# Building a graph's adjacency rows on TensorE: one 128-row product for two nodes, or one 64-row tile for each node

## The chip, the cores and the metric

One core of one Trainium2 chip runs the whole program. The metric is device microseconds of one execution, from the first to the last instruction on the core and what little lies around it; the median of several executions is compared. The program computes in float32.

## What is computed

A graph has 6,250 nodes with 128 features each and 200,000 edges, sorted by their destination `dst`. Two blocks follow each other. The first is a two-layer network in which each node `src` receives the weighted mean of its neighbours `x[dst]`; the second is a relational layer that gathers `h[src]` for each edge. Cut to what matters here:

```python
def _weighted_neighbor_mean(x, src, dst, w):
    msgs = x[dst] * w[:, None]
    agg = jax.ops.segment_sum(msgs, src, num_segments=num_nodes)
    wsum = jax.ops.segment_sum(w, src, num_segments=num_nodes)
    return agg / jnp.maximum(wsum, EPS_WSUM)[:, None]
# twice: h = relu(concatenate([x, neigh], axis=1) @ W.T + b), with the same edges
x = _layernorm(x + _L0_gnn_ref(x, edge_index, edge_weight, ...))
x = _layernorm(x + _L1_gnn_ref(x, src, dst, edge_type_32, edge_weight1, ...))
```

Since both layers of the first block use the same edges and weights, the sum over edges is a product with one dense matrix: the weighted adjacency, with a row for each `dst` and a column for each `src` (6,272 by 6,272 with padding).

## The kernel before, in words

The program has four stages one after another. The **preparation** (to about 60 us) loads the edge lists, finds where each node's edges begin, and stores an "edge record" of three numbers for each edge to HBM. The **adjacency stage** (60 to 1005 us) builds the matrix row by row and stores it to HBM. The **two layers** (1011 to about 2130 us) read it back twice and multiply. The **relational layer** (the rest) gathers rows of the node table. The change touches the second half of the preparation and the adjacency stage alone.

A *window* is two consecutive nodes (`WIN = 2`), 3,136 windows in all. An edge with destination v and source s is turned into two numbers: a high key, (v minus the window's first node) times 49 plus s // 128, which lies in 0..97, and a low key, s % 128. If the window's edges lie on the 128 partitions, one matmul of a one-hot matrix of the high keys, weighted (128 x 98), with a one-hot matrix of the low keys (128 x 128) yields the two nodes' rows as a 98 x 128 block. The other edges that fall on the 128 partitions have keys outside 0..97 and hit no column.

The work comes in 25 blocks `k` of 128 windows, and in batches `n` of 16 windows (196 of them).

- **POOL** (L354 to L382): `rows_of(g)` gathers, by an indirect DMA for each block, 128 values of `dst` around each window's beginning (L359); `gather(k)` then gathers the 128 edge records from the window's first edge on (L367), one indirect DMA for each block. Three blocks are buffered, and `gather(k)` waits until block k-3 was transposed. `gather(0)` to `gather(2)` stand between `rows_of(1)` and `rows_of(2)` in POOL's queue.
- **VectorE** finds the offsets (`offsets_found`, L754 to L762: for each block one comparison with a sum, L758, each waited for, then three small operations for the group; groups 0 and 1 ahead of the stage, groups 2 and 3 in the middle of blocks 0 and 1), forms the keys (`keys`, L783), and for each batch (`batch(n)`, L795 to L807) compares 16 windows' high keys with the numbers 0..97 (`S1`, L800, 128 x 1568), low keys with 0..127 (`S2`, L802, 128 x 2048), and multiplies the last seven windows of `S1` with the edge weights (L806, 128 x 686). `batch(n)` waits until batch n-2 was multiplied, since there are two slots. `places` (L789) is a small operation in each of the first 13 blocks, which reads PSUM.
- **ScalarE** copies the transposed keys out of PSUM (`copied`, L417; `tiles`, L424), weights the first nine windows of the batch (`weighted`, L432, 128 x 98 each), and evicts the products (L449): four windows are one bank, 98 x 512. It issues the weightings of batch n+1 between the evictions of batch n.
- **TensorE** transposes the keys (L543) and, for 13 blocks, other edge lists (L554), and multiplies (L572). Four windows are a group (`GROUP = 4`) that fills one of five banks; group g waits until group g-5 was evicted. A float32 matmul shows as two MATMUL rows, each with a weight load (PEld).
- **SP** stores each batch when its four groups are evicted (L311, 784 KB), from one of three buffers `ST`.

```python
def batch(n):
    if n >= 2:
        dve.wait_ge(s_bmm, (n - 1) * BATCH // GROUP)
    ...
    nc.vector.tensor_tensor(S1[:, half, :], iota[:, 0:M1]..., each(K1T, n)..., ALU.is_equal)   # L800
    nc.vector.tensor_tensor(S2[:, half, :], iota[:]..., each(K2T, n)..., ALU.is_equal)         # L802
    nc.vector.tensor_tensor(S1[:, rest, :], S1[:, rest, :], each(WWT, n)[:, BY_ACT:, :]..., ALU.mult)   # L806
```

Of the kernel before, what the change touches and what calls it, by code (L numbers as in the profile page):

```python
# [5 lines left out]
P = 128  # L6
# [6 lines left out]
HI = NPAD // P  # L13
# [10 lines left out]
M1 = WIN * HI  # L24
WBLK = -(-NWIN // P)
GROUP = 4
BATCH = 16
RING1 = 32
BY_ACT = 9
# [38 lines left out]
def regular(nc, flag, x, src, dst, etype, w, w1, lin1, b1, lin2, b2, Wrel, wcomp, brel, out):  # L68
    with ExitStack() as ctx:
# [23 lines left out]
        vwin = sb("vwin", [P, 3, WBLK])  # L93
        cnt = sb("cnt", [P, 4, WBLK])
        idx1 = sb("idx1", [P, WBLK], I32)
        idx2 = sb("idx2", [P, WBLK], I32)
# [13 lines left out]
        def cut(at, n):  # L110
# [5 lines left out]
        S1 = cut(3136, RING1 * M1).rearrange("p (r m) -> p r m", m=M1)  # L116
        S2 = cut(6272, RING1 * P).rearrange("p (r c) -> p r c", c=P)
        ST = cut(10368, 3 * BATCH * P).rearrange("p (s r) -> p s r", s=3)
        NATD = cut(16512, TBLK * (P + 1)).rearrange("p (k c) -> p k c", c=P + 1)
        HEADS = cut(18192, TBLK * P)  # L120
        GR = cut(19856, 3 * 3 * P).rearrange("p (r c a) -> p r a c", r=3, a=3)
        GR_rows = cut(19856, 3 * 3 * P).rearrange("p (r c) -> p r c", r=3)
        KEY = cut(21008, 2 * P).rearrange("p (r c) -> p r c", r=2)
        HI_AT = cut(19856, TBLK * P)
# [4 lines left out]
        COUNTED = cut(21264, P)  # L129
# [3 lines left out]
        DG = ([cut(10368 + k * P, P) for k in range(11)] + [h1_flat[:, 4992 + k * P:5120 + k * P] for k in range(7)]  # L133
              + [cut(21392 + k * P, P) for k in range(7)])
# [52 lines left out]
        s_g = [sem(f"window_gathered{j}") for j in range(3)]  # L187
        s_keys = sem("keys_made")
# [77 lines left out]
        def _(sp):  # L266
# [23 lines left out]
            sp.dma_start(NATD2i[:, 0:12, :], blocks_of(dst, P, P)).then_inc(s_nat2, 16)  # L290
            sp.dma_start(NATD2i[0:TAIL - 1, 12, :], tiles_of(dst, P + 12 * P * P, TAIL - 1, P)).then_inc(s_nat2, 16)
            sp.dma_start(NATD2i[TAIL - 1:TAIL, 12, 0:HALF_TILE], tiles_of(dst, WHOLE * P, 1, HALF_TILE)).then_inc(s_nat2, 16)
# [16 lines left out]
            for n in range(NWIN // BATCH):  # L309
                sp.wait_ge(s_ev, (BATCH // GROUP) * (n + 1))  # L310
                sp.dma_start(A_d[n * BATCH:(n + 1) * BATCH].rearrange("w q c -> q w c"),  # L311
                             ST[0:M1, n % 3, :].rearrange("p (w c) -> p w c", c=P)).then_inc(s_st[n % 3], 16)

            for j in range(3):
                sp.wait_ge(s_st[j], 16 * len(range(j, NWIN // BATCH, 3)))
# [23 lines left out]
        def _(pool):  # L339
# [51 lines left out]
        def _(act):  # L391
# [18 lines left out]
            nc.scalar.activation(WT_sb[:].rearrange("p a b -> p (a b)"), bank(4), ACT.Copy).then_inc(s_wtc, 1)  # L410
# [15 lines left out]
            def weighted(n, q):  # L426
# [8 lines left out]
            for q in range(BATCH // GROUP):  # L435
                weighted(0, q)
            for k in range(WBLK):
                if k + 1 < WBLK:
                    copied(k + 1)
                per = windows_in(k) // GROUP  # L440
                for i in range(per):
                    g = k * P // GROUP + i
                    n = g // (BATCH // GROUP)
                    if n + 1 < NWIN // BATCH:
                        weighted(n + 1, g % (BATCH // GROUP))
                    act.wait_ge(s_bmm, g + 1)
                    if g % (BATCH // GROUP) == 0 and n >= 3:
                        act.wait_ge(s_st[n % 3], 16 * (n // 3))
                    nc.scalar.activation(ST[0:M1, n % 3, (g % 4) * 512:(g % 4) * 512 + 512], bank(g % 5)[0:M1, :], ACT.Copy).then_inc(s_ev, 1)  # L449
                    if i == 8 and k < TBLK:  # L450
# [71 lines left out]
        def _(pe):  # L522
            pe.wait_ge(s_const, 2)
            pe.wait_ge(s_ident, 2)
            for k in range(TBLK):
                pe.wait_ge(s_diag, k + 1)
                nc.tensor.matmul(bank(k // 4, P, k % 4 * P), ones[:], DIAG[:, k, :], start=True, stop=True).then_inc(s_heads, 1)
            pe.wait_ge(s_bad, 1)
            nc.tensor.matmul(bank(5, 1), ones[:], bad[:, 3:4], start=True, stop=True).then_inc(s_badsum, 1)
            pe.wait_ge(s_small, N_SMALL)  # L530
            for j in range(4):
                last = nc.tensor.transpose(bank(4, P, j * P), wtmp[:, j, :], ident[:])
# [1588 lines left out]
```

## Time and profile before

| what | value |
|---|---|
| median of 3 runs | 4294.9 us (4291.47 to 4296.08) |
| the profiled execution's own time | 4291.64 us |
| its span, first to last instruction | 4289.8 us |
| busy share of the span | PE 74%, DVE 50%, POOL 47%, ACT 30% |
| mean granted TensorE clock | 0.827 of full speed |

PE is TensorE's matmuls, PEld its weight loads, DVE VectorE, ACT ScalarE, POOL GpSimd, SP the engine that issues most DMAs. L802 is line 802 of the kernel. The *chain of waits* is the work that ended last, followed back from the last instruction; its rows give a start, a length and what it was, and the length of a step counts until the next step begins. In the *timeline* a row gives start, length, engine, line, operands, how many instructions were merged into it, and in brackets how long the engine sat idle before and what ended that. The shares of the whole span are averages over four stages with different limits, so a change in one stage has to be read in that stage.

### The profile page before, as it was taken

To read this page: it belongs to the slowest core of one execution; us is meant where nothing else is said; L and a number is where in the kernel's file an instruction comes from. 1 tells how busy PE (TensorE), PEld (TensorE's weight loads), DVE (VectorE), ACT (ScalarE), POOL (GpSimd) and SP (SyncE) were. 2 spreads that over 40 slices of the span, in tenths; PEclk is the share of its full clock that TensorE was granted. 3 is DMA by queue.
4 is the path that set the end of the run, shared out by engine and by line. 5 is a ranking of instruction groups with operands and counts; after the bars stand their busy time and mean duration, and the time that the engine had idled before them with its cause. 6 is when DMAs were issued, how large, how long until landed. Compare 5 with 4: busy or idle time off the path is not lost.

```text
span 4289.8 us, 45790 instructions
## 1 busy us (share of the span) xinstructions
PE 3195.8 (74%) x15623; PEld 2373.5 (55%) x15623; DVE 2143.5 (50%) x3672; ACT 1266.2 (30%) x3392; POOL 2005.2 (47%) x1634
## 2 busy tenths in 40 slices
PE   4888888888999999999966556656655665565562
PEld 3777777775544445544445555555545555554551
DVE  8999999996666661100132332333333333333325
ACT  6999999993000000000011111111111111111111
POOL 5156674800000000000037777777777777777770
PEclk7999999999999999999976666666666666667665
DMA  6666666667877887888841222212122112121221
GB/s 189 171 173 176 177 172 176 171 171 244 287 251 249 264 291 247 265 293 283 269 123 52 52 52 52 53 53 53 52 53 52 52 52 52 52 53 52 53 52 38
DMA packets 448478, 602.93 MB, mean 141 GB/s; under 512 B 36109, under 2 KB 369843, under 8 KB 448243
## 3 DMA queue, kind: packets, MB, share of 16 engines
q1 hardware_dynamic: 395667, 490.50, 37.0%
q0 software_dynamic: 52576, 109.42, 9.8%
q8 instruction: 132, 2.16, 0.2%
q14 instruction: 103, 0.84, 0.1%
HBM read 432.82 MB, written 166.96 MB: 140 GB/s over the span
## 4 chain that ended last, share of the span: by engine, by line
PE 33%; POOL 29%; DVE 23%; issue 11%; DMA 2%; ACT 1%; another core or an unknown queue 0%; DVEq 0%; POOLq 0%; SPq 0%; ACTq 0%
POOL arena L387 29%; PE PS L633 24%; DVE arena L802 9%; DVE arena L800 8%; PE PS L680 4%; DVE arena L806 4%; PE PS L672 2%; DMA arena<-x_table,rec 2%; PE PS L610 1%; PE PS L608 1%; PE PS L572 0%; DVE arena L740 0%; PE PS L609 0%; ACT arena L499 0%; DVE bn L854 0%
## 5 line engine op out<-in xcount | busy, mean ns | idle before, releaser
L387 POOL DMA_INDIRECT arena<-x_table,rec x1568 | 1511.6, 964 | 1834.8 <-DMA x_table<-X 1357.2
L672 PE MATMUL PS<-arena 128*128 128x128 f32 x3136 | 624.5, 362 | 756.5 <-DMA arena<-x_table,rec 743.2
L672 PEld LDWEIGHTS PS<-arena 128*128 128x128 f32 x3136 | 554.2, 263 | 812.8 <-issue 770.0
L572 PE MATMUL PS<-arena 128*98 128x128 f32 x6272 | 779.6, 278 | 159.4 <-issue 92.3
L572 PEld LDWEIGHTS PS<-arena 128*98 128x98 f32 x6272 | 705.2, 166 | 231.0 <-issue 127.3
L499 ACT ACTIVATE arena<-PS 128x512 f32<-128x512 f32 x392 | 234.1, 597 | 1702.2 <-PE PS L672 1702.2
L916 DVE TENSOR_TENSOR arena<-PS,rec 128x128 f32<-128x128 f32 x98 | 28.6, 292 | 1140.0 <-PE PS L661 1140.0
L367 POOL DMA_INDIRECT arena<-edge_records,idx x25 | 438.8, 17553 | 315.1 <-PE PS L543 298.4
L432 ACT ACTIVATE arena<-arena 128x98 f32<-128x98 f32 x1764 | 554.5, 373 | 64.3 <-DVE arena L800 62.0
L633 PE MATMUL PS<-arena,X 128*128 128x512 f32 (+1 forms) x1274 | 522.8, 569 | 11.0 <-DMA arena<-adjacency 11.0
L633 PE MATMUL PS<-arena,H 128*128 128x512 f32 (+1 forms) x1274 | 519.2, 568 | 0.0
L680 PE MATMUL PS<-arena,Wr 128*128 128x256 f32 x1568 | 478.7, 471 | 26.3 <-ACT arena L499 26.3
L449 ACT ACTIVATE arena<-PS 98x512 f32<-98x512 f32 x784 | 459.0, 586 | 0.9 <-PE PS L572 0.9
L802 DVE TENSOR_TENSOR arena<-iota,H 128x2048 f32<-128x2048 f32 x196 | 456.5, 2329 | 0.0
L680 PEld LDWEIGHTS PS<-arena,Wr 128*128 128x128 f32 x1568 | 373.0, 245 | 118.9 <-ACT arena L499 52.5
L888 DVE TENSOR_TENSOR arena<-arena 128x1536 f32<-128x1536 f32 (+1 forms) x192 | 343.9, 1791 | 145.9 <-DMA arena<-adjacency 141.2
L633 PEld LDWEIGHTS PS<-arena,X 128*128 128x128 f32 x1274 | 241.8, 191 | 280.5 <-issue 232.6
L633 PEld LDWEIGHTS PS<-arena,H 128*128 128x128 f32 x1274 | 241.2, 190 | 271.0 <-issue 232.5
L935 DVE TENSOR_TENSOR XT<-XT,PS 128x16 f32 x1568 | 268.6, 171 | 227.5 <-PE PS L680 29.7
L800 DVE TENSOR_TENSOR arena<-iota,H 128x1568 f32<-128x1568 f32 x196 | 358.4, 1828 | 1.5 <-PE PS L572 1.4
L923 DVE TENSOR_TENSOR arena<-arena 128x512 f32<-128x512 f32 x392 | 247.4, 693 | 3.6 <-DVE arena L916 0.3
L849 DVE TENSOR_TENSOR arena<-PS,arena 128x512 f32<-128x512 f32 (+1 forms) x26 | 16.8, 659 | 418.5 <-PE PS L633 354.7
(127 smaller groups left out, 1451.7 us busy)
## 6 DMA issues: line engine op xcount, KB each, us to landing
arena<-adjacency SPq DMA_DIRECT2D x294, 768.0 KB, 4.2
adjacency<-arena SPq DMA_DIRECT2D x196, 784.0 KB
arena<-adjacency SPq DMA_DIRECT2D x98, 832.0 KB, 4.4
arena<-x_table,rec POOLq DMA_INDIRECT x1568, 2.5
x_table<-X SPq DMA_DIRECT2D x10, 256.0 KB, 4.0
edge_records<-H SPq DMA_DIRECT2D x1, 2304.0 KB
out<-X SPq DMA_DIRECT2D x9, 256.0 KB
arena<-in_dst SPq DMA_DIRECT2D x1, 774.0 KB
```

Source lines behind the costliest of these rows:

```text
L367: pool.indirect_dma_start(GR_rows[:, k % 3, :], None, rec_d, bass.IndirectOffsetOnAxis(ap=idx2[:, k:k + 1], axis=0)).then_inc(s_g[k % 3], 16)
L387: pool.indirect_dma_start(G[:, t % 32, :], None, x1_d, bass.IndirectOffsetOnAxis(ap=SRC[:, t:t + 1], axis=0)).then_inc(s_gath[q % 8], 16)
L432: nc.scalar.activation(S1[:, r, :], S1[:, r, :], ACT.Copy, scale=WWT[:, v:v + 1]).then_inc(s_wa, 1)
L449: nc.scalar.activation(ST[0:M1, n % 3, (g % 4) * 512:(g % 4) * 512 + 512], bank(g % 5)[0:M1, :], ACT.Copy).then_inc(s_ev, 1)
L572: last = nc.tensor.matmul(bank(g % 5, P, j * P)[0:M1, :], S1[:, r, :], S2[:, r, :], start=True, stop=True)
L633: last = nc.tensor.matmul(bank(bank0 + c, nb * P), (X, H1)[l][:, k, :], AB[n % 4][:, off:off + nb * P], start=(k == 0), stop=(k == NBLK - 1))
L672: last = nc.tensor.matmul(bank(q, P, i * P), G[:, t % 32, :], C[s % 2][:, 4 * q + i, :, :].rearrange("p b j -> p (b j)"), start=True, stop ...
L680: last = nc.tensor.matmul(bank(4 + s % 2, RING * SPAN), Wr[:, b, :], UB[s % 2][:, b, :, :].rearrange("p t j -> p (t j)"), start=(b == 0), ...
L800: nc.vector.tensor_tensor(S1[:, half, :], iota[:, 0:M1].unsqueeze(1).to_broadcast([P, BATCH, M1]), each(K1T, n).to_broadcast([P, BATCH, M1 ...
L802: nc.vector.tensor_tensor(S2[:, half, :], iota[:].unsqueeze(1).to_broadcast([P, BATCH, P]), each(K2T, n).to_broadcast([P, BATCH, P]), ALU. ...
L888: nc.vector.tensor_tensor(ACC[p % 2][:, 0:width], ACC[p % 2][:, 0:width], AB[n % 4][:, 0:width], ALU.add).then_inc(s_acc, 1)
L935: nc.vector.tensor_tensor(a, a, bank(4 + s % 2, SPAN, i * SPAN), ALU.add).then_inc(s_add, 1)
```

## The change

Each node gets 64 partitions of its own. The edge records are gathered twice for each block (64 records from the first node's beginning, 64 from the second's), side by side, so that the transposition puts the first node's edges on partitions 0 to 63 and the second's on 64 to 127. The high key is then compared with 49 numbers: 0..48 on the lower half, 49..97 on the upper (`hi_of`). `S1` has 49 columns for each window in place of 98. Each window takes two matmuls with 64 rows and 49 columns, one on either half of the array; the second node of window t-1 is issued behind the first node of window t, and the two write different banks. The numbers are put into PSUM bank 4 once, by a product with the identity, and VectorE compares from there. Eight windows are a group of two banks; an eviction reads 113 partitions and 1,024 columns. There are three slots in place of two, ScalarE weights seven windows in place of nine, and each batch is stored by two DMAs. The offsets take two comparisons of 192 values for each block in place of one of 128.

```diff
-GROUP = 4
+SIDE = P // 2
+EVICTED = SIDE + HI
+FETCH = P + SIDE
+GROUP = 8
-RING1 = 32
-BY_ACT = 9
+SLOTS = 3
+BY_ACT = 7
...
             for n in range(NWIN // BATCH):
                 sp.wait_ge(s_ev, (BATCH // GROUP) * (n + 1))
-                sp.dma_start(A_d[n * BATCH:(n + 1) * BATCH].rearrange("w q c -> q w c"),
-                             ST[0:M1, n % 3, :].rearrange("p (w c) -> p w c", c=P)).then_inc(s_st[n % 3], 16)
+                for d in range(WIN):
+                    sp.dma_start(A_d[n * BATCH:(n + 1) * BATCH, d * HI:(d + 1) * HI, :].rearrange("w q c -> q w c"),
+                                 ST[d * SIDE:d * SIDE + HI, n % 3, :].rearrange("p (w c) -> p w c", c=P)).then_inc(s_st[n % 3], 16)
...
-                pool.indirect_dma_start(GR_rows[:, k % 3, :], None, rec_d,
-                                        bass.IndirectOffsetOnAxis(ap=idx2[:, k:k + 1], axis=0)).then_inc(s_g[k % 3], 16)
+                for d in range(WIN):
+                    pool.indirect_dma_start(GR_rows[:, k % 3, d, :], None, rec_d,
+                                            bass.IndirectOffsetOnAxis(ap=idx2[:, d, k:k + 1], axis=0)).then_inc(s_g[k % 3], 16)
...
-                for i in range(BY_ACT * q // 4, BY_ACT * (q + 1) // 4):
-                    v, r = n * BATCH + i, n % 2 * BATCH + i
+                for i in (range(0, 4), range(4, BY_ACT))[q]:
+                    v, r = n * BATCH + i, n % SLOTS * BATCH + i
                     nc.scalar.activation(S1[:, r, :], S1[:, r, :], ACT.Copy, scale=WWT[:, v:v + 1]).then_inc(s_wa, 1)
...
+            def evicted(g):
+                n, q = divmod(g, BATCH // GROUP)
+                if q == 0 and n >= 3:
+                    act.wait_ge(s_st[n % 3], 32 * (n // 3))
+                act.wait_ge(s_bmm, g + 1)
+                nc.scalar.activation(ST[0:EVICTED, n % 3, q * GROUP * P:(q + 1) * GROUP * P].rearrange("p (j b c) -> p b j c", b=2, c=P),
+                                     PS[0:EVICTED, q * 1024:(q + 1) * 1024].rearrange("p (b j c) -> p b j c", b=2, c=P), ACT.Copy).then_inc(s_ev, 1)
...
+            pe.wait_ge(s_hi, 2)
+            nc.tensor.matmul(bank(4, P), ident[:], iota[:], start=True, stop=True)
+            nc.tensor.matmul(bank(4, HI, P), ident[:], hi_of[:], start=True, stop=True).then_inc(s_num, 1)
...
+            def node(t, d):
+                r = t // BATCH % SLOTS * BATCH + t % BATCH
+                part = slice(d * SIDE, (d + 1) * SIDE)
+                at = bank(t // GROUP % 2 * 2 + t % 2, P, t % GROUP // 2 * P)
+                return nc.tensor.matmul(at[d * SIDE:d * SIDE + HI, :], S1[part, r, :], S2[part, r, :], start=True, stop=True)
...
-                    pe.wait_ge(s_s2, n + 1)
-                    pe.wait_ge(s_wa, BY_ACT * n + min(GROUP * (q + 1), BY_ACT))
-                    if GROUP * (q + 1) > BY_ACT:
-                        pe.wait_ge(s_s1, n + 1)
-                    if g >= 5:
-                        pe.wait_ge(s_ev, g - 4)
+                    if q == 0:
+                        pe.wait_ge(s_s2, n + 1)
+                        pe.wait_ge(s_wa, BY_ACT * n + 4)
+                    if g >= 2:
+                        pe.wait_ge(s_ev, g - 1)
                     for j in range(GROUP):
-                        r = (g * GROUP + j) % RING1
-                        last = nc.tensor.matmul(bank(g % 5, P, j * P)[0:M1, :], S1[:, r, :], S2[:, r, :], start=True, stop=True)
-                    last.then_inc(s_bmm, 1)
+                        t = g * GROUP + j
+                        if q == 0 and j == 4:
+                            pe.wait_ge(s_wa, BY_ACT * (n + 1))
+                        if q == 0 and j == BY_ACT:
+                            pe.wait_ge(s_s1, n + 1)
+                        node(t, 0)
+                        if t:
+                            last = node(t - 1, 1)
+                        if t and j == 0:
+                            last.then_inc(s_bmm, 1)
...
+            dve.wait_ge(s_iota, 1)
+            nc.vector.tensor_copy(hi_of[0:SIDE, :], iota[0:SIDE, 0:HI]).then_inc(s_hi, 1)
+            nc.vector.tensor_scalar(hi_of[SIDE:P, :], iota[SIDE:P, 0:HI], float(HI), None, ALU.add).then_inc(s_hi, 1)
...
                 for k in ROW_GROUPS[g]:
-                    link(nc.vector.tensor_scalar(COUNTED, DG[k], vwin[:, 0, k:k + 1], None, ALU.is_lt, ALU.add,
-                                                 accum_out=cnt[:, 2, k:k + 1]))
+                    for d, v in enumerate((0, 3)):
+                        link(nc.vector.tensor_scalar(COUNTED, DG[k], vwin[:, v, k:k + 1], None, ALU.is_lt, ALU.add,
+                                                     accum_out=cnt[:, 2 + d, k:k + 1]))
...
-                if n >= 2:
-                    dve.wait_ge(s_bmm, (n - 1) * BATCH // GROUP)
-                half = slice(n % 2 * BATCH, (n % 2 + 1) * BATCH)
-                nc.vector.tensor_tensor(S1[:, half, :], iota[:, 0:M1].unsqueeze(1).to_broadcast([P, BATCH, M1]),
-                                        each(K1T, n).to_broadcast([P, BATCH, M1]), ALU.is_equal).then_inc(s_hot, 1)
-                nc.vector.tensor_tensor(S2[:, half, :], iota[:].unsqueeze(1).to_broadcast([P, BATCH, P]),
+                if n >= SLOTS:
+                    dve.wait_ge(s_bmm, (n - SLOTS + 1) * BATCH // GROUP)
+                slot = slice(n % SLOTS * BATCH, (n % SLOTS + 1) * BATCH)
+                nc.vector.tensor_tensor(S1[:, slot, :], bank(4, HI, P).unsqueeze(1).to_broadcast([P, BATCH, HI]),
+                                        each(K1T, n).to_broadcast([P, BATCH, HI]), ALU.is_equal).then_inc(s_hot, 1)
+                nc.vector.tensor_tensor(S2[:, slot, :], bank(4, P).unsqueeze(1).to_broadcast([P, BATCH, P]),
                                         each(K2T, n).to_broadcast([P, BATCH, P]), ALU.is_equal).then_inc(s_s2, 1)
```

Left out are the places of the buffers in SBUF, the check of the input's order (which now looks 64 edges ahead), four products that fill banks 0 to 3 once so that the evicted partitions 49 to 63 hold something, and the clamps of the offsets.

## Rows read from the trace of the kernel before

**Rows 1.** The page, part 4: the chain of waits, share of the span by line.
```profile
POOL arena L387 29%; PE PS L633 24%; DVE arena L802 9%; DVE arena L800 8%; PE PS L680 4%; DVE arena L806 4%; PE PS L672 2%; DMA arena<-x_table,rec 2%; PE PS L610 1%; PE PS L608 1%; PE PS L572 0%; DVE arena L740 0%; PE PS L609 0%; ACT arena L499 0%; DVE bn L854 0%
```

**Rows 2.** Busy time of the engines in the adjacency stage, 60 to 1001 us.
```profile
core 0: us, PE busy (x) PEld busy (x) DVE busy (x) ACT busy (x) POOL busy (x), PEclk, DMA share, GB/s
60.00:1001.00 941.00, 786.16 (x6366) 715.21 (x6367) 932.39 (x659) 881.35 (x2651) 471.97 (x32) 0.99 0.61 172
```

**Rows 3.** Groups of instructions by line and shape, 60 to 1001 us.
```profile
L572 PE MATMUL PS<-arena 128*98 128x128 f32 x6245 | 776.4, 278 | 159.0 <-issue 91.9 <-DVE arena L802 66.9
L432 ACT ACTIVATE arena<-arena 128x98 f32<-128x98 f32 x1761 | 553.6, 373 | 64.3 <-DVE arena L800 62.0
L802 DVE TENSOR_TENSOR arena<-iota,H 128x2048 f32<-128x2048 f32 x196 | 456.5, 2329 | 0.0
...
L783 DVE TENSOR_SCALAR arena<-arena,vwin 128x128 f32<-128x128 f32 x23 | 8.0, 346 | 6.5 <-DMA arena<-edge_records,idx 6.5
```

**Rows 4.** The chain of waits in order of time, inside the stage: start, length, what.
```profile
79.00 1.70 DVE arena L800
80.70 2.20 DVE arena L802
82.90 0.78 DVE arena L806
...
88.37 0.20 DVE rec L789
```

**Rows 5.** Timeline of ACT inside the stage.
```profile
300.13 0.59 ACT L449 ACTIVATE arena<-PS 98x512 f32<-98x512 f32 x1
300.61 0.44 ACT L417 ACTIVATE H<-PS 128x128 f32<-128x128 f32 x2
300.93 0.29 ACT L417 ACTIVATE arena<-PS 128x128 f32<-128x128 f32 x1
301.08 0.67 ACT L432 ACTIVATE arena<-arena 128x98 f32<-128x98 f32 x2
301.62 0.62 ACT L449 ACTIVATE arena<-PS 98x512 f32<-98x512 f32 x1
```

**Rows 6.** Timeline of PE (two batches in the stage) and PEld (relational layer).
```profile
106.35 3.66 PE L572 MATMUL PS<-arena 128*98 128x128 f32 x32
...
142.00 5.45 PE L572 MATMUL PS<-arena 128*98 128x128 f32 x32 [3.49 <-DVE arena L802]
...
2501.19 0.97 PEld L661 LDWEIGHTS PS<-wcd,arena 128*128 128x128 f32 x8
```

**Rows 7.** Timeline of PE in the two layers: 128 rows, then one row.
```profile
1221.65 0.39 PE L609 MATMUL PS<-WT_sb,arena 128*128 128x128 f32 x2
1221.97 0.48 PE L610 MATMUL PS<-bias,ones 1*128 1x128 f32 x2
```

**Rows 8.** Timeline of POOL: gathers of edge records.
```profile
46.81 0.95 POOL L367 DMA_INDIRECT arena<-edge_records,idx  x1 [0.30 <-issue]
...
299.67 24.04 POOL L367 DMA_INDIRECT arena<-edge_records,idx  x1 [13.88 <-issue]
...
526.81 90.34 POOL L367 DMA_INDIRECT arena<-edge_records,idx  x1 [13.52 <-PE PS L543]
```

**Rows 9.** The chain of waits in order of time, end of the preparation.
```profile
46.81 6.17 DMA arena<-edge_records,idx
...
55.21 0.37 DVE arena L758 x2
...
57.15 0.18 DVE cnt L760
...
59.88 0.15 DVE flag L823
```

**Rows 10.** The chain of waits in order of time, end of the stage.
```profile
998.22 2.21 DVE arena L802
...
1005.53 5.72 DMA adjacency<-arena
```

More of the change, by code:

```diff
@@ L92, in regular @@
         iota = sb("iota", [P, P])
-        vwin = sb("vwin", [P, 3, WBLK])
-        cnt = sb("cnt", [P, 4, WBLK])
+        vwin = sb("vwin", [P, 4, WBLK])
+        cnt = sb("cnt", [P, 6, WBLK])
         idx1 = sb("idx1", [P, WBLK], I32)
-        idx2 = sb("idx2", [P, WBLK], I32)
+        idx2 = sb("idx2", [P, 2, WBLK], I32)
+        hi_of = sb("hi_of", [P, HI])
         hc = sb("hc", [P, TBLK])
@@ L115, in regular @@
         WWT = cut(0, NWIN)
[L116 to L124, printed above, removed]
+        S1 = cut(3136, SLOTS * BATCH * HI).rearrange("p (r m) -> p r m", m=HI)
+        S2 = cut(5488, SLOTS * BATCH * P).rearrange("p (r c) -> p r c", c=P)
+        ST = cut(11632, 3 * BATCH * P).rearrange("p (s r) -> p s r", s=3)
+        NATD = cut(17776, TBLK * (P + 1)).rearrange("p (k c) -> p k c", c=P + 1)
+        HEADS = cut(19456, TBLK * P)
+        GR = cut(21120, 3 * 3 * P).rearrange("p (r c a) -> p r a c", r=3, a=3)
+        GR_rows = cut(21120, 3 * 3 * P).rearrange("p (r h c) -> p r h c", r=3, h=2)
+        KEY = cut(22272, 2 * P).rearrange("p (r c) -> p r c", r=2)
+        COUNTED = cut(22528, FETCH)
+        HI_AT = cut(21120, TBLK * P)
         NATW = cut(0, TBLK * P).rearrange("p (k c) -> p k c", c=P)
@@ L132, in regular @@
         REC_of = h1_flat[:, 0:3 * TBLK * P].rearrange("p (n a) -> p a n", a=3)
-        DG = ([cut(10368 + k * P, P) for k in range(11)] + [h1_flat[:, 4992 + k * P:5120 + k * P] for k in range(7)]
-              + [cut(21392 + k * P, P) for k in range(7)])
+        DG = ([cut(15232 + k * FETCH, FETCH) for k in range(11)] + [h1_flat[:, 4992 + k * FETCH:4992 + (k + 1) * FETCH] for k in range(6)]
+              + [XT[:, 5504 + k * FETCH:5504 + (k + 1) * FETCH] for k in range(4)] + [rec[:, j, TILES - FETCH:TILES] for j in range(4)])
         NATS, NATE, NATN = (XT[:, j * TBLK * P:(j + 1) * TBLK * P].rearrange("p (k c) -> p k c", c=P) for j in range(3))
@@ L187, in regular @@
         s_g = [sem(f"window_gathered{j}") for j in range(3)]
+        s_hi = sem("high_parts_numbered")
+        s_num = sem("numbers_spread")
         s_keys = sem("keys_made")
@@ L409, in _ @@
             act.wait_ge(s_wt, 1)
-            nc.scalar.activation(WT_sb[:].rearrange("p a b -> p (a b)"), bank(4), ACT.Copy).then_inc(s_wtc, 1)
+            nc.scalar.activation(WT_sb[:].rearrange("p a b -> p (a b)"), bank(7), ACT.Copy).then_inc(s_wtc, 1)
             def copied(k):
@@ L429, in weighted @@
                     act.wait_ge(s_hot, n + 1)
-                for i in range(BY_ACT * q // 4, BY_ACT * (q + 1) // 4):
-                    v, r = n * BATCH + i, n % 2 * BATCH + i
+                for i in (range(0, 4), range(4, BY_ACT))[q]:
+                    v, r = n * BATCH + i, n % SLOTS * BATCH + i
                     nc.scalar.activation(S1[:, r, :], S1[:, r, :], ACT.Copy, scale=WWT[:, v:v + 1]).then_inc(s_wa, 1)
+            def evicted(g):
[5 more added lines that the diff above has]
+                                     PS[0:EVICTED, q * 1024:(q + 1) * 1024].rearrange("p (b j c) -> p b j c", b=2, c=P), ACT.Copy).then_inc(s_ev, 1)
             copied(0)
-            for q in range(BATCH // GROUP):
-                weighted(0, q)
+            weighted(0, 0)
+            weighted(0, 1)
             for k in range(WBLK):
@@ L439, in _ @@
                     copied(k + 1)
-                per = windows_in(k) // GROUP
-                for i in range(per):
+                for i in range(windows_in(k) // GROUP):
                     g = k * P // GROUP + i
-                    n = g // (BATCH // GROUP)
+                    n, q = divmod(g, BATCH // GROUP)
                     if n + 1 < NWIN // BATCH:
[L445 to L450, printed above, removed]
+                        weighted(n + 1, q)
+                    evicted(g)
+                    if i == 4 and k < TBLK:
                         tiles(k)
@@ L530, in _ @@
             pe.wait_ge(s_small, N_SMALL)
+            pe.wait_ge(s_headc, 4)
+            for b in range(4):
+                nc.tensor.matmul(bank(b), ident[:], Wr[:, 0:4, :].rearrange("p a b -> p (a b)"), start=True, stop=True)
             for j in range(4):
-                last = nc.tensor.transpose(bank(4, P, j * P), wtmp[:, j, :], ident[:])
+                last = nc.tensor.transpose(bank(7, P, j * P), wtmp[:, j, :], ident[:])
             last.then_inc(s_wt, 1)
@@ L725, in _ @@
             link(nc.vector.tensor_scalar(vwin[:, 2, :], vwin[:, 0, :], float(HI), None, ALU.mult))
+            link(nc.vector.tensor_scalar(vwin[:, 3, :], vwin[:, 0, :], 1.0, None, ALU.add))
             nc.vector.tensor_scalar(vwin[:, 1, :], vwin[:, 0, :], -1.0, 0.5, ALU.mult, ALU.add).then_inc(s_win, 1)
```

32 lines of the change are left out of this document (17 added, 15 removed).

## The prediction

> **What bounds the kernel now.** I read the chain of waits first [rows 1]. Nearly a third of it is the relational layer's gather and a quarter the two layers' products; this change touches neither. The three VectorE lines of the adjacency stage (802, 800, 806) hold 9 + 8 + 4 = 21% of the span, while TensorE's line 572 holds none although it has thousands of matmuls. The stage view [rows 2] says the same: in 941 us VectorE is busy for 932, ScalarE for 881, TensorE for 786, and the DMA engines at 0.61. So VectorE sets the pace, and the reader should see how close the others follow: ScalarE has 6% left. The groups [rows 3] show who waits for whom: TensorE and ScalarE wait for lines 802 and 800, and VectorE waits for almost nothing, 6.5 us in all, for gathered edge records. Last I read the pace itself in the chain in order of time [rows 4]: 1.70 + 2.20 + 0.78 = 4.68 us for a batch of 16 windows, times 196 batches = 917 us.
>
> **VectorE's part.** From 1568 to 2048 elements the step grows by 0.50 us [rows 4], so 1.042 ns an element and 0.067 us for the instruction; line 806 fits (686 x 1.042 + 67 = 782 ns). S1 falls to 784 elements: 1.70 - 0.82 = 0.88. S2 keeps its 2.20. The weighting goes from 7 x 98 to 9 x 49 = 441 elements: 0.78 - 0.255 = 0.525. A batch comes to 3.61 us, 1.07 less; over 196 batches 210 us less.
>
> The comparisons now take their numbers from PSUM. The nearest row is line 789, which reads PSUM and 128 elements in 0.20 us [rows 4], that is 0.133 + 0.067: the same price as from SBUF, so I cost the move at nothing. The Trainium skill, "VectorE: DVE Perf Modes", section on the TRN2 errata, puts the fixed cost at 58 cycles from SBUF and 120 from PSUM; by it two instructions in each batch would cost 2 x 62 / 0.96 GHz x 196 = 25 us more, an estimate from that page, and the sum would end 25 us higher. The row here shows no such difference in the step, so the measurement decides.
>
> The offsets get dearer. A comparison takes 0.37 us and a small operation 0.18 [rows 9]; 64 more values add 0.067, so 0.44. Groups 2 and 3 stand in VectorE's queue in the middle of blocks 0 and 1: 14 x 0.44 + 5 x 0.18 = 7.0 us each in place of 7 x 0.37 + 3 x 0.18 = 3.1, so 7.8 us more, and all of it on the path, as nothing else feeds TensorE meanwhile. Group 1 stands ahead of the stage: 12 x 0.44 + 0.9 = 6.2 in place of 2.8, 3.4 more.
>
> **POOL and the gathers.** 25 gathers become 50, each of half the bytes. POOL takes 0.95 + 0.30 us for one where VectorE leaves it alone [rows 8]. Ahead of the stage the first block's pair ends 1.25 us later, and the second block's pair is issued by 46.81 + 3 x 1.25 = 50.6 and lands, with the 6.17 us of [rows 9], at 56.7, some 2 us behind the place where group 1's comparisons began (55.2). Behind them in POOL's queue stand the row gathers of groups 2 and 3, 17 us at 1.25 each, needed only after six batches (22 us): covered. Inside the stage the same gather takes 24 us and up to 90 [rows 8] beside VectorE instructions with two SBUF operands, and the 90 us ones end too late: these are the 6.5 us of VectorE's waits [rows 3]. With lines 800 and 802 reading one operand from PSUM only the weighting, 0.5 of 3.6 us, still has two. I expect short gathers and no such wait. Bounds: at 1.25 us a block needs 2.5 of 29 us; at 24 us each it would need 48 and POOL would set the pace at 6 us a batch. I take the first, since only instructions of the kind that goes away stand beside the long ones.
>
> **TensorE's part.** Before, a batch is 32 passes in 3.66 us [rows 6]; less the 0.27 us that the last one trails (its mean is 0.278 [rows 3]) that is 0.109 us a pass, 3.50 us a batch. After, 64 passes of the same 128 columns, on half arrays. Lower bound: two halves run side by side and a window keeps its two passes' 0.219 us, 3.50 us a batch. Upper bound: they never do, 0.438 us and 7.0 us a batch. I take the lower: consecutive products share neither array rows, columns nor bank, and loads don't bind. Eight loads of 128 columns follow each other by (0.97 - 0.19) / 7 = 0.11 us [rows 6], so four of 49 columns are 0.17 us, under 0.219. Then TensorE lies just under VectorE's 3.61 us. Per block it adds seven transposes at 0.109, 0.8 us, against VectorE's keys and places, 0.22 + 0.20.
>
> **ScalarE's part.** A weighting of 98 columns is 0.54 / 2 = 0.27 us, an eviction of 512 columns 0.48, a copy of 128 columns 0.16 [rows 5]. The last two give 0.84 ns a column and 0.05 fixed, so an eviction of 1,024 is 0.91; 49 fewer columns make a weighting 0.226. A batch is 7 x 0.226 + 2 x 0.91 = 3.40 us; before, 9 x 0.27 + 4 x 0.48 = 4.35. With the copies (six of 0.16 a block) 3.5: under VectorE again, by 3%.
>
> **Stores.** The same bytes in 3.61 us raise the DMA share to 0.61 x 4.68 / 3.61 = 0.79. The engines' work alone is 0.61 x 4.68 = 2.9 us a batch; the landing of 5.7 us [rows 10] has three buffers, over 9 us. Covered; the second issue per batch waits behind nothing but the first on SP.
>
> **The sum**, against the profiled execution (4291.6 us; the median of the runs is 3.3 higher, within their spread). Before, the first comparison starts at 60.0 [rows 9] and the last S2 ends at 1000.4 [rows 10]. After: the start moves by 3.4 + 2 + 0.2 (one more small operation) to 65.6; 196 x 3.61 - 0.5 = 707; 23 keys 5.1 and 13 places 2.6; groups 2 and 3 14.0. The last S2 ends at 794.4, 206 us earlier. The tail is the same, plus 0.4 us of a longer last eviction. I set aside 9 us because three engines now lie within 3%: during the two 7 us pauses TensorE idles, and after the shorter pause of before 32 passes took 5.45 in place of 3.66 us at the lower clock [rows 6], 1.8 us each time; the rest is slips among evictions, with two buffers in place of five. So 206 - 0.4 - 9 = 196 us less: **4096 us**, on its own 4080 (no slips, waits shorter than counted) to 4130 (0.17 us of slip in each batch).
>
> **The rivals.**
> (1) *Two eviction buffers bind.* Group g+2 waits for the eviction of g. Eight windows last 1.75 us; if the eviction starts behind four weightings (0.90 + 0.91, and 0.14 until it lands) that is 1.95, 0.2 lost for each group: 3.9 us a batch, 4150; with twice that slip, 4190. For it: ScalarE is at 97%. Against it: the weightings of 4 and 3 are placed so that each eviction meets its group, and three slots let VectorE run on. Chance 0.09.
> (2) *The half arrays don't run side by side*, or the clock stays at its lower level on half-filled arrays: 7.0 us a batch, TensorE sets the pace, 196 x 7.0 + 65.6 + 14 = 1452 us to the last product in place of 1005: **slower, 4740**. It decides from 0.226 us a window on (VectorE's 3.61 / 16) and is slower than before from 0.293 on (4.68 / 16). For it: no row of before runs two tiles at once. Chance 0.11. If they overlap in part, three passes' time a window, 5.25 us a batch: 4393, chance 0.06.
> (3) *Each change of tile drains the array.* From 128 rows to one row, the load stands 0.21 us behind the last pass where passes otherwise follow at 0.11, and the next two passes are 0.21 apart [rows 7]. At 0.42 us a node a window takes 0.84, 13.4 us a batch: about 6000. The Trainium skill, "TensorEngine Tiling (Array Packing)", Key Properties, says that a change of the tiling mode drains the engine and a change of the tile alone doesn't. By that rule only the transposes between the products pay, some 0.4 us a block; no row before shows the second half of it. Chance 0.03.
> (4) *Nothing comes of it*, because a limit I don't see (the split stores on few DMA engines, the gathers at 24 us) holds the batch near 4.7 us: 4290, chance 0.01.
>
> **How the numbers follow.** The forecast has 0.70. The range, 4075 to 4195, takes in it and rival 1, 0.79; the slower cases hold 0.20 and lie far off, so reaching for them would say nothing. About 0.2% (9 us) is what a measurement tells from no change: faster 0.79, same 0.01, slower 0.20.
>
> **What would show it.** In the profile after: line 802's successor still steps at 2.20, S1 at 0.88, the weighting at 0.53; PE's 64 passes in about 3.6 us with starts in pairs; gathers near 1 us; the first load of adjacency rows at about 815 us in place of 1011, and everything behind it shifted unchanged. VectorE waiting for TensorE for long would say rival 1, 2 or 3, told apart by the passes' starts; steps of 0.95 and 2.27 would say that PSUM costs after all.

## The result, and the profile after

The changed kernel takes 4517.8 us (median of eight runs, 4511.9 to 4547.5) against 4295.5 us of the kernel before on the same chip. The ratio is 1.053, 95% interval 1.051 to 1.055: 222 us slower, where 196 us less were forecast. The profiled execution took 4512.1 us, its span is 4510.4.

The chain of waits by line (the page's part 4, answering to [rows 1]):

```profile
POOL arena L394 29%; PE PS L666 23%; DMA adjacency<-arena 17%; ACT arena L447 4%; PE PS L713 3%; SPq L317 2%; PE PS L705 2%; DMA arena<-x_table,rec 2%; ACT arena L439 1%; PE PS L643 1%; PE PS L641 1%; PE PS L581 1%; DVE arena L777 0%; PE PS L642 0%; DVE bn L894 0%
```

VectorE's 21% are gone. In their place stand the stores of the adjacency rows, 17% of the span, which before were not among the lines shown, with ScalarE's eviction (447) and SP's issue of the stores (317) beside them. Stage by stage, for the whole stage and for 500 us within it (answering to [rows 2]):

```profile
core 0: us, PE busy (x) PEld busy (x) DVE busy (x) ACT busy (x) POOL busy (x), PEclk, DMA share, GB/s
66.00:1220.00 1154.00, 828.96 (x12665) 777.70 (x12665) 741.94 (x689) 713.41 (x1870) 47.61 (x50) 0.92 0.48 142
200.00:700.00 500.00, 359.70 (x5523) 335.80 (x5524) 318.72 (x277) 313.14 (x833) 20.79 (x22) 0.93 0.49 143
```

Before, one engine was busy 99% of the stage. Now the busiest is busy 72%, so none of the five sets the pace. The DMA share looks as if it had room too: it fell from 0.61 to 0.48, and the GB/s with it. This is the row to stop at: a share of 0.49 means half of the time of sixteen engines, which may be all of the time of seven. The groups by line and shape in the stage (answering to [rows 3]), each with its idle time behind the bar:

```profile
L581 PE MATMUL PS<-arena 64*49 64x128 f32 x12544 | 810.6, 289 | 322.8 <-ACT arena L447 313.5 <-DVE arena L841 9.1
L841 DVE TENSOR_TENSOR arena<-PS,H 128x2048 f32<-128x2048 f32 x196 | 447.1, 2281 | 0.0
L447 ACT ACTIVATE arena<-PS 113x1024 f32<-113x1024 f32 x392 | 401.1, 1023 | 428.9 <-DMA adjacency<-arena 423.1 <-PE PS L581 5.1
...
L839 DVE TENSOR_TENSOR arena<-PS,H 128x784 f32<-128x784 f32 x195 | 190.0, 974 | 387.4 <-PE PS L581 387.4
L374 POOL DMA_INDIRECT arena<-edge_records,idx x44 | 41.9, 952 | 884.4 <-PE PS L562 877.1 <-issue 7.3
```

Read it as a circle: VectorE (839) waits 387 us for TensorE's products (581), these wait 314 us for ScalarE's eviction (447), and the eviction waits 423 us for a store. The store waits for no engine, so the circle ends there. The chain in order of time shows one turn (start, length, what):

```profile
590.84 7.89 DMA adjacency<-arena
...
598.76 1.02 ACT arena L447
599.78 0.67 ACT arena L439 x3
600.45 0.97 ACT arena L447
601.42 1.15 SPq L317
...
602.61 7.91 DMA adjacency<-arena
...
610.54 1.02 ACT arena L447
```

A store lands 7.9 us after its issue, and the eviction that needs its buffer starts as it lands. One turn of this chain takes 602.61 - 590.84 = 11.8 us, that is two batches. PE's timeline gives the pace directly (start, length):

```profile
599.93 3.70 PE L581 MATMUL PS<-arena 64*49 64x128 f32 x64 [1.91 <-ACT arena L447]
605.79 3.70 PE L581 MATMUL PS<-arena 64*49 64x128 f32 x64 [2.17 <-ACT arena L447]
```

The 64 products of a batch take 3.70 us, as the 32 of before took 3.66 [rows 6]; then TensorE waits 2.17 us. A batch takes 605.79 - 599.93 = 5.86 us where 3.61 was forecast and 4.68 measured before. SP's issues of the stores (shortest, median and longest in ns):

```profile
L317 SPq DMA_DIRECT2D adjacency<-arena x9: 2747/2842/3020, 588.0 to 611.3; - x9
```

An issue now lasts 2.8 us, where it lasted 0.31 before: SP can hand over a store only as fast as stores are carried away, two in each batch of 5.86 us. At the end of the stage (answering to [rows 10]) the last store starts 213 us later than before, 1218.21 against 1005.53, and everything behind it is shifted:

```profile
1218.21 7.88 DMA adjacency<-arena
1226.11 4.42 DMA arena<-adjacency
1230.57 11.16 PE PS L666 x24
```

### The profile page after: what moved, and what is told of

Same layout as the page of the kernel before. It is cut to its first block, busy times and chain, and to the rows that moved or that the text cites. A ratio compares the mean times of both kernels' runs of the same rounds, so it can differ in the third digit from the quotient of the medians.

```text
span 4510.4 us, 56880 instructions
## 1 busy us (share of the span) xinstructions
PE 3237.8 (72%) x21907; PEld 2434.3 (54%) x21907; DVE 1961.4 (43%) x3733; ACT 1095.7 (24%) x2608; POOL 1593.2 (35%) x1659
## 4 chain that ended last, share of the span: by engine, by line
PE 31%; POOL 29%; DMA 19%; issue 10%; ACT 6%; DVE 2%; SPq 2%; DVEq 0%; POOLq 0%; ACTq 0%
POOL arena L394 29%; PE PS L666 23%; DMA adjacency<-arena 17%; ACT arena L447 4%; PE PS L713 3%; SPq L317 2%; PE PS L705 2%; DMA arena<-x_table,rec 2%; ACT arena L439 1%; PE PS L643 1%; PE PS L641 1%; PE PS L581 1%; DVE arena L777 0%; PE PS L642 0%; DVE bn L894 0%
## 5 line engine op out<-in xcount | busy, mean ns | idle before, releaser
L581 PE MATMUL PS<-arena 64*49 64x128 f32 x12544 | 810.6, 289 | 322.8 <-ACT arena L447 313.5
L581 PEld LDWEIGHTS PS<-arena 64*49 64x49 f32 x12544 | 763.9, 131 | 367.4 <-issue 353.1
L447 ACT ACTIVATE arena<-PS 113x1024 f32<-113x1024 f32 x392 | 401.1, 1023 | 428.9 <-DMA adjacency<-arena 423.1
L841 DVE TENSOR_TENSOR arena<-PS,H 128x2048 f32<-128x2048 f32 x196 | 447.1, 2281 | 0.0
L374 POOL DMA_INDIRECT arena<-edge_records,idx x50 | 48.3, 965 | 886.2 <-PE PS L562 877.1
L839 DVE TENSOR_TENSOR arena<-PS,H 128x784 f32<-128x784 f32 x196 | 191.0, 974 | 387.4 <-PE PS L581 387.4
L439 ACT ACTIVATE arena<-arena 128x49 f32<-128x49 f32 x1372 | 349.4, 328 | 8.9 <-DVE arena L839 8.9
```

What stands on the lines that cost most here:

```text
L447: nc.scalar.activation(ST[0:EVICTED, n % 3, q * GROUP * P:(q + 1) * GROUP * P].rearrange("p (j b c) -> p b j c", b=2, c=P), PS[0:EVICTED, ...
L581: return nc.tensor.matmul(at[d * SIDE:d * SIDE + HI, :], S1[part, r, :], S2[part, r, :], start=True, stop=True)
L841: nc.vector.tensor_tensor(S2[:, slot, :], bank(4, P).unsqueeze(1).to_broadcast([P, BATCH, P]), each(K2T, n).to_broadcast([P, BATCH, P]), A ...
```

## The experiments

The theory, **E**: one DMA of n partitions is carried by as many engines as the largest number up to 16 that divides n. 98 partitions make 14 engines; 49 make 7, and the two stores of a batch share the same 7. Each of them then has 224 of a batch's 1,568 packets, which at 5.86 us is 26 ns a packet; the same packets on 14 engines would take 2.9 us.

The Trainium skill, "DMA: Bandwidth & Descriptors", section "Why a DMA increments its semaphore by 16 and not by 1", states this rule of the divisor, for the slowest dimension that is not of size one; a store of one partition counts by its 16 windows. The trace agrees. Beside its 512-byte packets each DMA leaves a few smaller ones, and their number is the one that E gives. The DMA lines of 200 to 700 us, before and after, show packets in all and issues:

```profile
DMA packets 166896, 87.61 MB, mean 175 GB/s; under 512 B 1694, under 2 KB 166177, under 8 KB 166849
...
adjacency<-arena SPq DMA_DIRECT2D x105, 784.0 KB
arena<-edge_records,idx POOLq DMA_INDIRECT x14, 26.3
```

```profile
DMA packets 135856, 71.37 MB, mean 143 GB/s; under 512 B 1547, under 2 KB 135448, under 8 KB 135800
...
adjacency<-arena SPq DMA_DIRECT2D x172, 392.0 KB
arena<-edge_records,idx POOLq DMA_INDIRECT x22, 4.4
```

Each gather has 16 of the small ones. That leaves (1694 - 14 x 16) / 105 = 14.0 for a store before and (1547 - 22 x 16) / 172 = 6.9 after. The same count gives 15.9 in run 6 below (128 partitions), 16.0 in run 7 (48 and 1), 6.9 in run 13 (119), and 1.5 in run 8 (2000 to 3000 us), where stores of 47 and 2 partitions alternate and E gives 1 and 2. Whether the engines are what costs the time is for the experiments.

The rivals: **T**, the half-array products and what hangs on them; **B**, the number of stores; **L**, their landing with three buffers. The kernels with 112 and more partitions also store rows that nothing reads, into a wider buffer.

**1. Away with the 49, in the kernel after** (48 + 48, and the two last rows as a third store):

```diff
-                    sp.dma_start(A_d[n * BATCH:(n + 1) * BATCH, d * HI:(d + 1) * HI, :].rearrange("w q c -> q w c"),
+                    sp.dma_start(A_d[n * BATCH:(n + 1) * BATCH, d * HI:d * HI + HI - 1, :].rearrange("w q c -> q w c"),
...
+                sp.dma_start(A_d[n * BATCH:(n + 1) * BATCH, HI - 1:M1:HI, :].rearrange("w q c -> q w c"),
+                             ST[HI - 1:EVICTED:SIDE, n % 3, :].rearrange("p (w c) -> p w c", c=P)).then_inc(s_st[n % 3], 16)
```

> The changed kernel with each batch's store in three DMAs: 48 partitions, 48 partitions, and the two that are left (partitions 48 and 112). The bytes are the same. Theory E (few DMA engines): a store of 49 partitions is carried by about half of the 16 DMA engines, and two such stores after each other set the batch at 5.86 us; 48 partitions use all of them, so VectorE's 3.61 us sets the pace again: 4085 to 4130 us. Rival T (the half-array products or the two-bank evictions hold the pace, and the waits for stores follow from that): 4450 to 4520 us. Rival B (more DMAs cost by their number): slower than 4518 us.

4222.3 us, ratio 0.983 (0.981 to 0.984). 295 us come back with one store more a batch, so T and B fall as the main cause; but E's number is missed by 90 us.

**2 and 3. The 49 in the kernel before**, whose products are untouched:

```diff
+                for d in range(WIN):
+                    sp.dma_start(A_d[n * BATCH:(n + 1) * BATCH, d * HI:(d + 1) * HI, :].rearrange("w q c -> q w c"),
+                                 ST[d * HI:(d + 1) * HI, n % 3, :].rearrange("p (w c) -> p w c", c=P)).then_inc(s_st[n % 3], 16)
```

> The kernel before with this one part of the change: each batch's 98 partitions stored in two DMAs of 49. Theory E: the store takes about 5.86 us a batch in place of 3.2, more than VectorE's 4.68, so 196 x 1.18 = 230 us more: 4510 to 4540 us, with ScalarE waiting for stores. Rival T: stores are still hidden, 4295 us within 10.

4564.9 us, ratio 1.062 (1.060 to 1.064), 25 us above E's range. The same cut at 48 (`for a, b in ((0, 48), (48, 96), (96, 98))`):

> The kernel before with each batch's 98 partitions stored in three DMAs of 48, 48 and 2. Theory E: the number of DMAs does not matter, only how many engines carry each: 4295 us within 10. Rival B (each DMA costs SP or the queue about 2.8 us, as its issue rows show after the change): 3 x 2.8 = 8.4 us a batch, about 5000 us.

4300.4 us, ratio 1.000 (0.999 to 1.001). The windows of the two, 49 + 49 and then 48 + 48 + 2 (columns as above):

```profile
200.00:700.00 500.00, 344.34 (x2684) 316.89 (x2685) 392.54 (x265) 371.94 (x1123) 16.74 (x11) 0.96 0.47 136
```

```profile
200.00:700.00 500.00, 422.66 (x3461) 383.82 (x3460) 500.00 (x343) 477.65 (x1443) 198.60 (x14) 1.00 0.73 176
```

The 49 alone make the kernel before as slow as the change made it, with its DMA share at 0.47 and VectorE no longer full; three stores of other sizes cost it nothing. Nothing else of the change is needed for the loss.

**4. Four store buffers** (`ST` cut for four batches, `% 4` in place of `% 3`, two slots of one-hots in place of three):

> The changed kernel with four store buffers in place of three (and two slots of one-hot matrices in place of three, for the room). Theory E: the stores' throughput binds, so another buffer only lengthens the queue: 4500 to 4530 us, with a store landing later by one batch. Rival L (the latency of a store against three buffers binds): four buffers shorten the pace to three quarters, 4.4 us a batch, about 4230 us.

4434.6 us, ratio 1.032 (1.029 to 1.034), between the two. 83 us come back, a fifth of the 422 that the kernel is above the forecast; the rest stays, so L has a part and is not the main cause. A batch now takes 500 / (5969 / 64) = 5.4 us (window of 200 to 700 us), so 24 ns for each of an engine's 224 packets. Run 8 below shows 23.4 for an engine that never pauses: with four buffers the seven engines have next to no room left, with three, by this pace, they stood idle for about half a microsecond a batch.

**5. One store of 112 partitions and one of 1**, rows of the unused partitions included:

```diff
-        A_d = nc.dram_tensor("adjacency", [NWIN, M1, P], F32).ap()
+        A_d = nc.dram_tensor("adjacency", [NWIN, P, P], F32).ap()
...
-                for d in range(WIN):
...
+                for a, b in ((0, 112), (112, 113)):
+                    sp.dma_start(A_d[n * BATCH:(n + 1) * BATCH, a:b, :].rearrange("w q c -> q w c"),
+                                 ST[a:b, n % 3, :].rearrange("p (w c) -> p w c", c=P)).then_inc(s_st[n % 3], 16)
```

> The changed kernel with each batch's store as 112 partitions (both nodes' rows and the 15 unused ones between them) and one more partition by itself; the matrix in HBM has 64 rows of 128 columns for each node in place of 49. 1,808 packets a batch in place of 1,568. After the first four runs two things can limit a store: the number of DMA engines that carry it (theory E), and that 48 neighbouring partitions are read by all engines at once through few ports, with packets of 30 to 40 ns in place of 27 (theory P). Under E and P together this store uses all engines and both halves of the partitions, as the one DMA of before did (124 packets in 0.25 us on fewer engines): about 3.3 to 3.7 us a batch, so VectorE or TensorE binds, 4090 to 4150 us. Under E alone, with the bytes as the limit once all engines work: 1808/1568 of the 4.4 us of the run with 48, 48 and 2: 5.1 us, 4350 us.

**4102.3 us** (4101.4 to 4106.3), ratio 0.955 (0.953 to 0.957): faster than both kernels, with 15% more bytes stored. Its windows, and its chain in order of time:

```profile
200.00:700.00 500.00, 495.73 (x8733) 479.10 (x8730) 494.59 (x432) 482.58 (x1294) 32.16 (x34) 1.00 0.94 259
```

```profile
504.85 0.88 DVE arena L839
505.73 2.20 DVE arena L841
507.93 0.53 DVE arena L845
```

VectorE, TensorE and ScalarE are all at 96 to 99%, and the chain is VectorE's three steps again, 3.61 us a batch.

**6. One store of all 128 partitions**:

> The changed kernel with each batch's store as one DMA of 128 partitions, 2,048 packets, the rows in HBM padded as in the run with 112 and 1, and evictions of 128 partitions. E and P: 2,048 packets at 124 to 140 in 0.25 us are 3.7 to 4.1 us a batch, 4120 to 4210 us, and slower than 112 and 1 by the bytes if stores bind in both. E alone: 5.7 us a batch, 4480 us.

4114.2 us, ratio 0.957 (0.955 to 0.960), just under the range of E and P together. (P in these two: packets out of 48 neighbouring partitions are slower, a reason tried for the 90 us that run 1 missed.)

**7. 48 + 1 for each node**, four stores a batch:

> The changed kernel with each node's 49 partitions stored as 48 and 1, four DMAs a batch, the bytes as in the change. Against the run with 48, 48 and 2 (4222 us) only the last rows are carried otherwise, spread by windows in place of two partitions. If those two partitions' 32 packets on few engines held the queue: 4130 to 4190 us. If the ports of 48 neighbouring partitions bind: 4200 to 4240 us. If the number of DMAs counts: slower than 4240.

4492.9 us, ratio 1.046 (1.043 to 1.048). Both ranges that go with E are missed; only the open branch, that the number of DMAs counts, is met. Every store has 16 engines, and yet the kernel is hardly better than the kernel after.

**8. 47 + 2 for each node**; 47 is prime:

> The changed kernel with each node's 49 partitions stored as 47 and 2. If the engines that carry a store are the largest number up to 16 that divides its partitions (theory E in its exact form): 47 is a prime over 16, one engine, 752 packets of about 23.4 ns one after the other, 17.6 us for each node and 35 us a batch: about 10200 us. If the number of engines follows the partitions' place or their count alone (rival: half the partitions, half the engines or ports): 47 is as good as 49, about 4500 us.

10,466 us (one run). The chain in order of time (start, length, what):

```profile
2990.35 17.60 SPq L318
...
3008.39 17.60 SPq L318
```

SP stands 17.6 us for each store of 47 partitions, whose 752 packets thus come one by one at 23.4 ns, as E's exact form had it, and the DMA share in the stage is 0.08, about one engine of sixteen.

**9. The compared numbers from SBUF**, in run 5's kernel (`hi_of` and `iota` in place of the two views of bank 4):

> The kernel with stores of 112 and 1 (4102 us), but VectorE compares from the numbers in SBUF again (this part of the change undone). By the prediction's reading the gathers of edge records then stand beside instructions with two SBUF operands all the time: 15 to 90 us each, as before, in place of 0.95, and there are two for each block of 29 us. If POOL becomes the bound: two gathers of 15 to 24 us a block, 30 to 48 us against 29, 4120 to 4600 us, with VectorE waiting for gathered records. Rival (the long gathers are hidden, the move to PSUM is worth nothing): 4102 us within 10. If PSUM operands cost VectorE anything, its steps shrink below 0.88 and 2.20 us.

4110.1 us (4101.4 and 4118.7), ratio 0.957 (0.952 to 0.962): between no difference and 16 us. The gathers lengthen; one of them takes 28.84 us (timeline of POOL):

```profile
540.79 28.84 POOL L374 DMA_INDIRECT arena<-edge_records,idx  x1 [0.30 <-issue]
```

VectorE waits 9.0 us in all for them. VectorE's steps are the 0.88 and 2.20 us of run 5 (304.97, 305.85, 308.05 in its timeline), so an operand from PSUM costs it nothing. Reading PSUM keeps the gathers short; for the time it is worth little here.

**10. Eight products of one half, then eight of the other**, in run 5's kernel:

```diff
-                        if t:
-                            last = node(t - 1, 1)
...
+                    for j in range(GROUP):
+                        last = node(g * GROUP + j, 1)
```

> The kernel with stores of 112 and 1 (4102 us), but the two nodes' products are no longer issued in turn: a group's eight products of the lower half first, then its eight of the upper half. If the halves run side by side only because consecutive products take turns (the prediction's lower bound of 0.219 us a window), nearly every window now takes four passes one after the other, 0.438 us: 7.0 us a batch, about 4740 us, TensorE binds. Rival (something else lets the 64 passes fit in 3.7 us, passes of half arrays being shorter): 4102 us within 20.

5465.2 us, ratio 1.273 (1.269 to 1.276). The windows of its stage:

```profile
200.00:2100.00 1900.00, 1900.00 (x11438) 1795.81 (x11435) 666.86 (x597) 655.50 (x1691) 35.87 (x38) 0.50 0.33 89
```

TensorE is busy all the time, at 1900 / (11438 / 64) = 10.6 us a batch, and the granted clock is 0.50 throughout, the lower of its two levels. The direction was expected, that level was not: the forecast of it was for the clock of the other runs.

**11 and 12. More stores**, all on 16 engines, in run 5's kernel, as `((0, 64), (64, 112), (112, 113))` and `((0, 32), (32, 64), (64, 112), (112, 113))`:

> The 112 partitions are stored in two DMAs, 64 and 48, so a batch has three stores (64 + 48 + 1), each on 16 engines, with the same packets as in the run with 112 + 1. Theory N (each further store costs the queue about 1.4 us once stores stand behind one another, whatever its size: three of them in 4.30 us a batch in the run with 48 + 48 + 2, four in 5.68 us in the run with 48 + 1 + 48 + 1): 4.2 to 4.3 us a batch, 4200 to 4240 us. Rival P (the packets of a store of 48 neighbouring partitions are longer, the number of stores costs nothing): 113 x 16 packets of at most 33 ns on 16 engines, 3.7 us a batch, 4100 to 4130 us.

4390.0 us, ratio 1.021 (1.020 to 1.023).

> Four stores for a batch, 32 + 32 + 48 + 1, each on 16 engines, with the same packets as in the run with 112 + 1. Theory N: 4 x 1.4 = 5.6 us a batch, 4470 to 4510 us. Rival P: the middle store is the only one of 48 partitions; 3.6 to 3.8 us a batch, 4100 to 4150 us.

4432.2 us, ratio 1.031 (1.030 to 1.033). P falls as the account: a packet does last 35 ns in the mean in run 11, but an engine's 113 make 4.0 us, and a batch takes 500 / (6151 / 64) = 5.2. N's numbers hold in neither: the third store cost 288 us, the fourth 42. And now E itself was in doubt, as two large stores behind one another seemed to lose nearly as much as seven engines. Three more runs, in run 6's kernel, part the two:

**13. One store of 119 = 7 x 17 partitions** (`ST[0:119, ...]`):

> One store for a batch, of 119 partitions (7 x 17), so that by theory E seven engines carry its 1,904 packets, 272 each: at the 28.1 ns of a packet in the kernel after, 7.6 us a batch, 196 x (7.6 - 3.61) = 782 us more than the single store of 128 partitions (4114): 4850 to 4950 us, DMA share near 0.47. Rival N (the number of stores is what costs, not the engines): one store, fewer bytes than with 128, 4100 to 4120 us.

4690.4 us, ratio 1.092 (1.090 to 1.094). The windows:

```profile
200.00:700.00 500.00, 337.94 (x4824) 317.47 (x4822) 279.08 (x242) 274.17 (x727) 17.03 (x18) 0.89 0.50 150
```

One store, 7% fewer bytes than with 128, and 576 us more. The share is 0.50, as with 49. N falls as the main cause. A batch takes 500 / (4824 / 64) = 6.6 us; the 272 packets of an engine come at 24 ns, so the expectation, at 28, was too high.

**14 and 15. 64 + 64, and four times 32**, the bytes of 128:

> The 128 partitions in two stores of 64 on 16 engines each, the bytes and packets of the single store of 128. Theory E with a small price of the second store: 3.6 to 3.9 us a batch, 4110 to 4180 us. Rival N (two large stores behind one another collide, as in the run with 64 + 48 + 1): 5.0 to 5.4 us a batch, 4380 to 4460 us; then most of the loss of the kernel after would come from the split itself.

4204.7 us, ratio 0.978 (0.976 to 0.980).

> The 128 partitions in four stores of 32 on 16 engines each. If only the number of stores matters, the 5.4 us a batch of the run with 32 + 32 + 48 + 1 or more: 4430 to 4520 us. If mixed sizes were what hurt there: 4110 to 4200 us.

4317.4 us, ratio 1.005 (1.004 to 1.007). With equal bytes on 16 engines one, two and four stores a batch take 4114, 4205 and 4317 us: about 90 us for the second and 56 for each of the next two.

## Why the prediction was wrong

The step that failed is **Stores**. It carried the DMA work over as bytes: "the same bytes in 3.61 us raise the DMA share to 0.79", 2.9 us a batch, "covered". The share of 0.61 is a mean over sixteen engines. It was read as having 0.39 to spare, without asking how many engines a store of 49 partitions has. With seven in place of 14 an engine carries 224 packets a batch in place of 112, and the batch takes the 5.86 us measured, above VectorE's 3.61 and even above the 4.68 of before. Against the forecast of 4096 the kernel is 422 us late. By the runs 313 of these are the engines (two stores on seven against two of 64 on sixteen, 4518 - 4205), about 90 the split in two (4205 - 4114), and 18 what the single store is above the forecast; the stores of the first pair also differ in bytes, as do the single store and the forecast's, so the shares are rough. The 83 us that the fourth buffer brings back lie within the first two.

The other steps can be read in run 5, where the stores bind no longer:

- **VectorE's part** held: 0.88, 2.20 and 0.53 us in the chain, the three numbers worked out. Numbers from PSUM cost nothing, as the row had said: the steps are the same with SBUF (run 9), and the whole kernel was 0 to 16 us slower there. By the estimate from "VectorE: DVE Perf Modes" of the Trainium skill 25 us more were due, and the trace does not show them.
- **POOL and the gathers** held: 0.95 us each in the kernel after (group of line 374), and VectorE's wait for them is gone. There the first S1 starts at 63.7, forecast 65.6.
- **TensorE's part** held: 3.70 us for 64 half-array products, against 3.50 + 0.27 = 3.77. That is the time of the 32 full products, though each of the 64 streams the same 128 columns [rows 6]: the halves run two at a time. The starts of the passes show it: in run 5 they follow by turns at 0.036 and 0.073 us, two in the 0.109 us of one pass before. In run 10 passes of the same half follow at 0.213 us, the 0.109 doubled by the lower clock, and only the few where the halves change overlap. Halved for the clock, its 10.6 us a batch would be 5.3 (an estimate), against 3.70 in turns.
- **ScalarE's part** was a little short: an eviction takes 1.02 us, 0.91 was worked out; it is busy 97% of the window of run 5, as foreseen, and TensorE waits for it 5 us in the whole stage.
- **The sum** of these steps, 4096 us, stands 6 us below what run 5 measured. Of its terms the restart after a 7 us pause was too small: the first 64 products after the two pauses take 5.83 and 6.30 us in place of 3.70, 2.1 and 2.6 more where 1.8 was set aside for each.
- **The rivals**: the fourth named the place, "the split stores on few DMA engines", and was given 0.01 and, unworked, the price of before. Worked out by 14 and 7 engines from the 2.9 us it would have given 5.8 us a batch, 196 x 2.2 = 430 us above the forecast, 4530: the measured time within 0.3%, and on the slower side. That closeness would be partly luck: 2.9 is a mean over sixteen engines, on the 14 that carried the stores it is 3.3, doubled 6.6, and what the seven needed was 5.86, idle time with three buffers included. The second and third, which held the 0.20 for slower, did not come about.

## What to carry to other kernels

When a tile's partition count changes, ask of each of its DMAs how many engines that count gives, and divide the packets by that number, not by sixteen: 49, 98, 112 and 119 partitions took 7, 14, 16 and 7 engines here, and 15% more bytes in stores of 112 + 1 were 416 us cheaper than the exact ones. A DMA share is a mean over sixteen engines, so 0.49 can be a full queue; look for what the waits end with, and for issues that lengthen (2.8 us here, 0.31 before). Where stores already follow each other without a pause, each further one a batch cost time here (42 us and more), so keep their number low.

## What the runs showed of the hardware that was not expected

An engine passes the 512-byte packets of a store at 23 to 26 ns each (752 in 17.6 us in run 8, 272 in 6.6 in run 13, 224 in 5.86 in the kernel after). Where few engines bind, the time of a batch's stores follows from their number.

Splitting a store has a price of its own when the queue is full, 56 to 90 us for one more store in each of 196 batches, 0.3 to 0.5 us. Stores of mixed sizes lose more: 64 + 48 + 1 took 4390 us, 48 + 1 + 48 + 1 took 4493, against 4317 for four of 32 with more bytes. In these mixed runs the stores bind although the engines are not full: the DMA share of 200 to 700 us is 0.79 in runs 1 and 11, 0.77 in run 12 and 0.66 in run 7, against 0.97 in run 6. Their packets are longer too: 33 to 36 ns in the mean, against 27 to 28 in the kernel after and in runs 6 and 13 (share of SP's queue times 16 x 500 us, over its packets; neighbouring packets overlap a little, so this is more than the pace). Why is open: neither a fixed price for each store nor slow neighbouring partitions fits all of these runs. The same holds for the 120 us that run 1 is above run 5.

In run 10 TensorE was granted the lower clock for the whole stage though it was busy 100% of it; the same products in alternating order, 99% busy in run 5, had 1.00. What in the order decides that was not tried.
